# Graph layer and mixture of experts: 100 tiles of 125 nodes in place of 98 of 128, and the end of the kernel in another order

### Which function is being tuned?

```python
xn  = layernorm(x)
hw  = xn @ gnn_W                                    # "features", 12500 x 256
x   = x + segment_sum(edge_weight[:, None] * hw[dst], src, 12500) + gnn_b
xm  = layernorm(layernorm(x)) * gamma + beta        # tokens of the experts
logits = xm @ Wr + br                               # 8 experts
top2, gate = softmax over the two highest logits of a token
y   = sum over its two experts e: gate_e * (gelu(xm @ W1[e] + b1[e]) @ W2[e] + b2[e])
out = x + y
```

### Which lines change?

A tile has 125 nodes, so that 12,500 nodes make 100 full tiles and 50 pairs; a list has 18 columns. The tile of an edge is found by a multiplication and a shift in place of a shift alone. The parts are 6, 8, 8, 8, 8, 7 and 5 pairs, and 149 expert groups result in place of 147. The last step of the loop holds two expert groups, and the others go to the tail. `route` is cut into `choose`, `place` and `gates` (the softmax weights, now behind the placing). In the tail the last norms, the router and the placing stand among the first three expert groups, and six pairs' takes in place of twelve stand in front of the last part's sends. If a tile has 2,264 entries or more (before: 2,392), the kernel takes a slow path over all 1,661 columns of edges; that path is not changed in kind.

```diff
-    TILES = ceil_div(N, P)
+    R = 125
+    TILES = N // R
     PAIRS = TILES // 2
-    LAST = N - (TILES - 1) * P
+    assert TILES * R == N and TILES % 2 == 0 and TILES <= P
...
-    CPT = 19
+    CPT = 18
     CAP = CPT * P
     FREE = CAP - SL
...
-    PART_PAIRS = [6, 8, 8, 8, 7, 7, 5]
+    PART_PAIRS = [6, 8, 8, 8, 8, 7, 5]
...
-        real = 2 * (min(b * 2 * P, N) - a * 2 * P)
-        return (real + NE * (GT - 1)) // GT
+        return (2 * (b - a) * 2 * R + NE * (GT - 1)) // GT
...
-    TAIL_GROUPS = list(range(g, GROUPS))
-    RING, YR, OR = 11, 9, 12
+    TAIL_GROUPS = STEP_GROUPS[-1][2:] + list(range(g, GROUPS))
+    STEP_GROUPS[-1] = STEP_GROUPS[-1][:2]
+    RING, YR, OR = 12, 9, 12
...
-        TOKENS_AT, ROUTER_AT, COUNT_AT, ROUTED_AT = 1, 2, 5, 6
-        TAKES_FIRST = 12
+        TAILS = len(TAIL_GROUPS)
+        TAKES_FIRST = 6
         def finals_by(n):
-            return min(max(0, min((3 * n - 1) // 2, TAKES_FIRST), (3 * n - 6) // 2), PARTS[-2][0])
+            return min(max(0, min(2 * (n - 3), TAKES_FIRST)) + max(0, (n - 7) * 13 // 8), PARTS[-2][0])
         def halves(groups):
-            k = ceil_div(len(groups), 2)
+            k = min(2, ceil_div(len(groups), 2))
...
-            sp.wait_ge(s_agg, TILES)
-            for j in range(OR):
-                load_final(j)
-            store_residual(LAST_PAIR)
...
+            sp.wait_ge(s_agg, TILES)
+            for j in range(OR // 2):
+                load_final(j)
+            load_group(TAIL_GROUPS[2])
+            store_residual(LAST_PAIR)
+            load_group(TAIL_GROUPS[3])
+            for j in range(OR // 2, OR):
+                load_final(j)
             for n in range(TAILS):
                 finish_pairs(finals_by(n), finals_by(n + 1))
-                if n + 2 < TAILS:
+                if 4 <= n + 2 < TAILS:
                     load_group(TAIL_GROUPS[n + 2])
...
-                            n = LAST if j == LAST_PAIR and t == 1 else P
                             q.indirect_dma_start(
                                 out=expert_in[:, :],
-                                out_offset=bass.IndirectOffsetOnAxis(ap=slot[0:n, 2 * j + t, k:k + 1], axis=0),
-                                in_=tok_ring[0:n, ring(j) + t, :], in_offset=None,
+                                out_offset=bass.IndirectOffsetOnAxis(ap=slot[:, 2 * j + t, k:k + 1], axis=0),
+                                in_=tok_ring[0:R, ring(j) + t, :], in_offset=None,
...
-            step(v.tensor_single_scalar(word0[:, 0:n], src_raw, 9, ALU.arith_shift_right))
+            scaled = part0
+
+            step(v.tensor_scalar(scaled, src_raw, float(TILE_SCALE), None, ALU.mult))
+            step(v.tensor_single_scalar(word0[:, 0:n], scaled, TILE_SHIFT + 2, ALU.arith_shift_right))
...
-                    last = v.tensor_scalar(onehot_w[:, s * CPT + c, :], iota_row[:, :], row_f[:, u:u + 1], edge_wf[:, u:u + 1],
+                    last = v.tensor_scalar(onehot_w[:, s * CPT + c, :], iota_row[:, 0:R], row_f[:, u:u + 1], edge_wf[:, u:u + 1],
                                            ALU.is_equal, ALU.mult)
...
+                        choose(i)
+                        place(i)
+                        gates(i)
...
-            left = iter(range(TAILS))
-
-            def beside():
-
-                n = next(left)
+            last = len(PARTS) - 1
+            residual_sum(LAST_PAIR)
+            move_xT(TAIL_GROUPS[0])
+            norms(LAST_PAIR)
+            add_b2(TAIL_GROUPS[0] - 1)
+            move_xT(TAIL_GROUPS[1])
+            add_b2(TAIL_GROUPS[0])
+            scores(LAST_PAIR)
+            choose(last)
+            move_xT(TAIL_GROUPS[2])
+            place(last)
+            add_b2(TAIL_GROUPS[1])
+            gates(last)
+            assert finals_by(3) == 0
+            for n in range(3, TAILS):
                 experts(TAIL_GROUPS[n])
                 for j in range(finals_by(n), finals_by(n + 1)):
                     final(j)
-
-            residual_sum(LAST_PAIR)
-            beside()
-            norms(LAST_PAIR)
-            for _ in range(1, ROUTER_AT):
-                beside()
-            scores(LAST_PAIR)
-            route(len(PARTS) - 1, beside)
-            for _ in range(TAILS - ROUTED_AT):
-                beside()
             add_b2(GROUPS - 1)
...
-            experts(T0G)
             stds(LAST_PAIR)
-            for n in range(1, TOKENS_AT):
-                experts(TAIL_GROUPS[n])
+            experts(TAIL_GROUPS[0])
             move_tokT(LAST_PAIR)
-            for n in range(TOKENS_AT, COUNT_AT - 1):
-                experts(TAIL_GROUPS[n])
+            experts(TAIL_GROUPS[1])
             weigh(len(PARTS) - 1)
-            for n in range(COUNT_AT - 1, TAILS):
-                experts(TAIL_GROUPS[n])
+            for g in TAIL_GROUPS[2:]:
+                experts(g)
...
-                    last = mm(ps[:, AGG + s, 0:D], onehot_w[:, s * CPT + c, :], gathered[:, s * CPT + c, :],
+                    last = mm(ps[0:R, AGG + s, 0:D], onehot_w[:, s * CPT + c, :], gathered[:, s * CPT + c, :],
...
-            for n, g in enumerate(TAIL_GROUPS):
+            experts(TAIL_GROUPS[0])
+            expert_T(TAIL_GROUPS[1])
+            transpose_tokens(LAST_PAIR)
+            expert_down(TAIL_GROUPS[0])
+            router(LAST_PAIR)
+            expert_up(TAIL_GROUPS[1])
+            expert_T(TAIL_GROUPS[2])
+            count(len(PARTS) - 1)
+            expert_down(TAIL_GROUPS[1])
+            expert_up(TAIL_GROUPS[2])
+            for g in TAIL_GROUPS[3:]:
                 experts(g)
-                if n + 1 == TOKENS_AT:
-                    transpose_tokens(LAST_PAIR)
-                if n + 1 == ROUTER_AT:
-                    router(LAST_PAIR)
-                if n + 1 == COUNT_AT:
-                    count(len(PARTS) - 1)
             expert_down(GROUPS - 1)
```

More of the change, by code:

```diff
@@ L99, in gnn_moe @@
     assert ROUNDS % 2 == 0 and 0 < TAIL < P
+    TILE_SCALE, TILE_SHIFT = 8389, 20
+    assert all(n * TILE_SCALE >> TILE_SHIFT == n // R for n in (0, R - 1, R, N - R, N - 1)) and R * TILE_SCALE - (1 << TILE_SHIFT) >= 16
+    assert 2 * N * (R * TILE_SCALE - (1 << TILE_SHIFT)) < 2 * R * TILE_SCALE
     NOBUCKET, NODES, EARLY = 127, 1 << 14, 2 * RC
-    assert N <= NODES - 2 * P
+    assert N <= NODES - 2 * P and NOBUCKET * R + R <= NODES
     DIGITS = 4
@@ L140, in gnn_moe @@
         g += m
-    TAIL_GROUPS = list(range(g, GROUPS))
-    RING, YR, OR = 11, 9, 12
+    TAIL_GROUPS = STEP_GROUPS[-1][2:] + list(range(g, GROUPS))
+    STEP_GROUPS[-1] = STEP_GROUPS[-1][:2]
+    RING, YR, OR = 12, 9, 12
     assert max(PART_PAIRS) + LATER + 1 <= RING
-    FREE_ROW = 2 * PART_PAIRS[-1]
-    assert PARTS[-1][0] % RING == 0 and FREE_ROW + 4 * 3 <= 2 * RING
+    FREE_ROW = 4
+    assert not {p % RING for p in range(*PARTS[-1])} & set(range(FREE_ROW // 2, FREE_ROW // 2 + 6))
     def part_of(p):
@@ L165, in gnn_moe @@
         edge_lists = nc.dram_tensor("edge_lists", [TILES * CAP, 2], f32, kind="Internal").ap()
-        residual = nc.dram_tensor("residual", [TILES * P, D], f32, kind="Internal").ap()
+        residual = nc.dram_tensor("residual", [N, D], f32, kind="Internal").ap()
         expert_in = nc.dram_tensor("expert_in", [SLOTS, D], f32, kind="Internal").ap()
@@ L175, in gnn_moe @@
         eps = sb("eps", [P, 1])
-        real_row = sb("real_row", [P, 1])
         group_ids = sb("group_ids", [1, GROUPS], i32)
-        logits = sb("logits", [P, TILES, NE])
-        slot = sb("slot", [P, TILES, 2], i32)
-        gate = sb("gate", [P, 2, TILES])
+        logits = sb("logits", [R, TILES, NE])
+        slot = sb("slot", [R, TILES, 2], i32)
+        gate = sb("gate", [R, 2, TILES])
         small0 = sb("small0", [P, 64])
-        small = sb("small", [P, 64])
+        small = sb("small", [R, 64])
         ARENA = 43840
@@ L240, in gnn_moe @@
         (eq, score, oh12, rdata, rreset, rcum, rlog) = carve(
-            sb("route", [P, MAXT * NE * 3 + KM * NE + 3 * NE * (KM + 1)]),
+            sb("route", [R, MAXT * NE * 3 + KM * NE + 3 * NE * (KM + 1)]),
             [((MAXT, NE), f32), ((MAXT, NE), f32), ((KM, NE), f32), ((NE, KM + 1), f32), ((NE * (KM + 1),), bf16),
              ((NE, KM + 1), f32), ((MAXT, NE), f32)])
[L244 to L247, removed]
+        m1, m2, pick = sb("m1", [R, MAXT]), sb("m2", [R, MAXT]), sb("pick", [R, MAXT])
+        falling = sb("falling", [R, NE])
+        rsmall = sb("rsmall", [R, 3, NE])
+        rcount = sb("rcount", [R, NE], i32)
         AGG, TOKT, LOGIT, XT, HB, YB = 0, 2, 3, 4, 5, 7
@@ L297, in gnn_moe @@
         list_rows = edge_lists.rearrange("r w -> (r w)").rearrange("(r w) -> r w", w=D)
-        x_tiles = x[0:(TILES - 1) * P, :].rearrange("(t p) d -> p t d", p=P)
-        out_tiles = out[0:(TILES - 1) * P, :].rearrange("(t p) d -> p t d", p=P)
-        res_tiles = residual.rearrange("(t p) d -> p t d", p=P)
+        x_tiles = x.rearrange("(t p) d -> p t d", p=R)
```

(104 more changed lines are left out.)

29 lines of the change are left out of this document (10 added, 19 removed).

### What did one profiled run look like?

One profiled execution on the slowest core, in us unless ns is written; L12 is line 12 of the kernel. 1 busy time (PEld: TensorE's weight loads), 2 busy tenths in 40 slices (PEclk: granted clock), 3 DMA queues, 4 the chain that ended last, 5 costly groups with the idle time before them and its releaser, 6 DMA issues.

```text
span 3436.7 us, 43551 instructions
## 1 busy us (share of the span) xinstructions
PE 2540.7 (74%) x13562; PEld 2187.5 (64%) x13562; DVE 1713.5 (50%) x4625; ACT 781.2 (23%) x1728; POOL 2336.9 (68%) x2396
## 2 busy tenths in 40 slices
PE   5888862545458776689866898679886888598894
PEld 5777762434357665578655777568775777487773
DVE  9999993343334343344443444434452444333444
ACT  3444420000012121122211222122221222123231
POOL 2333336777777777777777777777777777776477
PEclk8999986767689888899978999889998998899997
DMA  4555504444345443455534555445554555456687
GB/s 139 177 173 176 173 19 121 139 142 143 109 138 163 139 147 124 143 163 156 163 128 138 162 161 160 133 143 170 163 153 137 164 148 157 132 170 190 184 278 240
DMA packets 355716, 529.14 MB, mean 154 GB/s; under 512 B 65547, under 2 KB 279201, under 8 KB 355537
## 3 DMA queue, kind: packets, MB, share of 16 engines
q0 software_dynamic: 112288, 299.43, 29.0%
q1 hardware_dynamic: 190515, 176.17, 16.7%
q10 hardware_dynamic: 52734, 51.35, 4.5%
HBM read 379.43 MB, written 147.30 MB: 153 GB/s over the span
## 4 chain that ended last, share of the span: by engine, by line
POOL 56%; issue 25%; DVE 9%; PE 8%; DMA 1%; ACT 0%; ACTq 0%; SPq 0%; DVEq 0%; POOLq 0%
POOL U L586 49%; POOL expert_in L598 6%; PE ps L1455 3%; PE ps L1442 3%; DVE U L790 2%; DVE U L782 1%; PE ps L1392 1%; POOL U L627 1%; DVE small L733 1%; DMA U<-expert_in 1%; DVE U L700 1%; DVE U L1049 0%; DVE U L752 0%; DVE U L788 0%; DVE U L757 0%
## 5 line engine op out<-in xcount | busy, mean ns | idle before, releaser
L586 POOL DMA_INDIRECT U<-features,U x1862 | 1789.5, 961 | 573.1 <-issue 566.4
L1392 PE MATMUL ps<-U 128*128 128x256 f32 x3724 | 957.7, 423 | 630.2 <-DMA U<-features,U 630.0
L1392 PEld LDWEIGHTS ps<-U 128*128 128x128 f32 x3724 | 796.6, 216 | 779.6 <-DMA U<-features,U 649.2
L1455 PE MATMUL ps<-U 128*128 x2352 | 541.9, 384 | 21.6 <-ACT U L1230 16.8
L1442 PE MATMUL ps<-U 128*128 128x256 f32 x2352 | 534.4, 380 | 17.6 <-DVE U L947 15.7
L894 DVE TENSOR_SCALAR U<-iota_row,U 128x128 f32<-128x128 f32 x1862 | 487.9, 360 | 25.2 <-PE ps L1392 24.1
L1442 PEld LDWEIGHTS ps<-U 128*128 128x128 f32 x2352 | 447.2, 190 | 82.4 <-DVE U L947 21.8
L1455 PEld LDWEIGHTS ps<-U 128*128 128x128 f32 x2352 | 438.2, 191 | 90.6 <-issue 36.4
L1230 ACT ACTIVATE U<-ps,U 128x256 f32<-128x256 f32 x588 | 241.3, 471 | 947.6 <-PE ps L1442 947.0
L947 DVE COPY U<-ps 128x512 f32<-128x512 f32 x147 | 101.5, 690 | 620.8 <-PE ps L1282 616.6
L539 POOL DMA_INDIRECT edge_lists<-U,list_at x128 | 164.9, 1289 | 357.4 <-issue 215.4
(11 more groups left out here) (150 smaller groups left out, 1915.7 us busy)
## 6 DMA issues: line engine op xcount, KB each, us to landing
expert_in<-zeros SPq DMA_DIRECT2D x74, 512.0 KB, 6.0
U<-expert_in SPq DMA_DIRECT2D x147, 256.0 KB, 4.0
expert_out<-U ACTq DMA_DIRECT2D x147, 256.0 KB, 3.1
U<-features,U POOLq DMA_INDIRECT x1862
U<-in_b SPq DMA_DIRECT2D x147, 128.0 KB, 3.7
residual<-U SPq DMA_DIRECT2D x49, 256.0 KB, 3.8
U<-residual SPq DMA_DIRECT2D x49, 256.0 KB, 5.3
U<-in_x SPq DMA_DIRECT2D x25, 500.0 KB
```

The costliest lines, as they stand in the source:

```text
L586: q.indirect_dma_start(out=gathered[:, s * CPT + c, :], out_offset=None, in_=features[:, :], in_offset=bass.IndirectOffsetOnAxis(ap=src_ro ...
L1392: last = mm(ps[:, AGG + s, 0:D], onehot_w[:, s * CPT + c, :], gathered[:, s * CPT + c, :], start=(c == 0), stop=(c == CPT - 1))
L1455: last = mm(ps[:, YB, j * D:(j + 1) * D], hT[:, k, j * P:(j + 1) * P], W2_all[:, bass.ds(e * (KH * D) + k * D, D)], start=(k == 0), stop=( ...
```

### How long did it take before?

| | |
|---|---|
| median of 3 runs | 3444.44 us (3442.36 to 3447.04) |
| profiled execution, own time | 3438.56 us |
| span of the profiled execution | 3436.7 us |
| TensorE matmul busy | 2540.7 us (74%) |
| GpSimd busy | 2336.9 us (68%) |
| VectorE busy | 1713.5 us (50%) |
| GpSimd in the chain that ended last | 56% ("issue": 25%) |
| copy of 128x512 float32 on VectorE, mean of line 947 | 690 ns |
| one-hot of half a sorting round (line 774), in the chain | 1.39 us |

### Did it help?

Slower: a run takes 2.4% more time than it did.

| | before | after |
|---|---|---|
| median | 3445.74 us (4 runs, 3442.36 to 3447.1) | 3525.98 us (4 runs, 3524.51 to 3528.39) |
| ratio | | 1.0235, 95% interval 1.0217 to 1.0253 |
| span of the profiled execution | 3436.7 us | 3526.4 us |
| last gather issued | 3111.7 us | 3089.9 us |
| from the end of that gather to the end | 324 us | 436 us |

What follows compares the result with a forecast made beforehand. GpSimd was taken to bound the kernel, through its gathers and indirect DMAs, in the tail too. Terms -74 + 5 - 16 + 5 - 7 = -87 us gave 3357 us, range 3334 to 3384.

Steps and rivals of the forecast that it cites:

- One indirect DMA costs 1.27 us.: GpSimd, first to last gather: each indirect DMA takes 1.27 us of the span, whatever TensorE does beside it.
- the 74: GpSimd up to the last gather: 62 fewer gathers, 4 more sends, so 58 fewer indirect DMAs, saving 74 us.
- The direct transfers: Residual loads, out stores and x loads: taken as unchanged, with no term in the forecast sum.
- First stage and gathers: Up to the last gather: 58 fewer indirect DMAs save 74 us; the first stage grows by about 5 us.
- Routing earlier in the tail: Tail: tokens placed about 45 us after the last gather; about 12 of GpSimd's 28 us wait stay, -16 us.
- half of 13: Tail: GpSimd's 13 us wait for finals may go or return as a wait for answers; half taken, -7 us.
- The slow path of a full list: A list outgrowing 2,264 entries: 1,661 serial columns add 6 ms or more, some 9,800 us; chance of slower overall 0.04.

### Why was the prediction wrong?

The forecast was 3357 us, 87 us faster; the change made the kernel 80 us slower. The main cause: transfers of 125 rows are dearer than transfers of 128, in two places: the indirect ones, which the forecast priced as if they kept 128 rows, and the direct ones, for which it had no term. With both back at 128 (or cut into 112 and 13), in a kernel that keeps the tiles of 125 nodes, the 18 columns and the new tail, the time was 3357.7 us against 3440.6 of the kernel before, timed beside it.

- **"One indirect DMA costs 1.27 us."** Carried over to the sends and takes, this is the step that failed first. The price was read from DMAs of 128 rows and applied to 400 sends and takes that the change makes 125 rows long. They cost GpSimd 1.21 and 1.23 us of work in place of 0.98 and 0.97: 180 of them among the gathers took back 42 us of the 74, and the 220 in the tail cost 58 us more work (200 x 0.267 and 20 x 0.217). With 128 rows in them again, and nothing else undone, the kernel took 3482.5 us against 3526.0.
- **The direct transfers were not in the sum at all.** The forecast counted GpSimd's work in the tail and took the residual loads, out stores and x loads for unchanged, since their number and bytes hardly change. This term, put at nothing, is the second step that failed, and the larger one. Their partitions went from 128 to 125, and the issue of a residual load on the SyncE queue from a median of 0.42 us to 2.43. Expert inputs stand behind them in SyncE's program: the first one's issue began at 3133.7 us, after six loads that had been begun at 3121.3. TensorE waited 112.9 us of the tail for inputs (9.0 before), answers came late, and GpSimd waited 69 us for finals and answers (13 before). With these transfers alone made 128, or 112 and 13, partitions, the kernel took 3449.5 us; with 125 partitions in residual stores, residual loads and out stores alone put into the kernel before, 3555.7 us against 3440.6.
- **What it is about 125.** The kernel before with 120 partitions in the same transfers took 3444.6 us against 3443.6: it is not that some partitions are missing. Twelve residual loads of 262,144 bytes were issued in 8.76 us, 359 GB/s. Six of 256,000 took 11.54 us in the changed kernel, 133 GB/s or 0.37 of that, and twelve of 256,000 took 27.82 us in the kernel before with 125 partitions, 110 GB/s or 0.31; twelve of 245,760, with 120 partitions, took 10.40 us, 284 GB/s or 0.79. It looks as if a good part of the 16 DMA engines had been left out at 125. No row shows single engines, and an x load of 125 partitions, which stands alone, was issued in 0.28 us, so this is inferred from the rates: slow transfers behind which the next issue waits, and not a dear issue. The Trainium skill, DMA: Bandwidth & Descriptors, section "Why a DMA increments its semaphore by 16 and not by 1", says that a transfer is split over the largest number of engines up to 16 that divides its outermost sizes: 5 for 125, 15 for 120, 16 for 128. By that rule the rates would be 5/16, 0.31, for 125 and 15/16, 0.94, for 120; the traces agree on 125 (0.31 and 0.37) and give less for 120 (0.79).
- **First stage and gathers: right in the main.** 62 gathers fewer, and a first stage that is 1.1 us longer (I had put 5). With both back at 128 the last gather was issued at 3048.5 us against 3111.7, 63 us earlier; the forecast had 69. The missing 6 us are near what this row varies by: with only direct transfers altered, the kernel before issued its last gather at 3115.0 and 3121.0 us.
- **Routing earlier in the tail: right in kind.** I counted 45 us from the last gather to the placed tokens. In the changed kernel it was 57 us, of which 12.67 were TensorE's wait for one expert input in front of the count; with both back at 128 it was 46 us, GpSimd waited 15.9 us for it (I had 12) and 4.5 us for finals and answers (I had half of 13), and the tail took 306 us against 324 (I had 306). That this kernel's 3357.7 us meet the forecast's 3357 is in part luck: the kernel before took 3440.6 us beside it and 3444.4 where the forecast began, so the gain was 83 us and not 87.
- **The slow path of a full list**, which I named as the strongest way to a slower time, was not taken: the gathers start at 532.0 us, as before (530.9). The loss came from a place that the forecast had not listed, so its range of 3334 to 3384 us and its 0.04 for slower were far too sure.

### What carries over to other kernels?

When a tile's row count changes, price again every transfer that has that count, also those whose bytes and number stay: 125 for 128 made the issue of residual loads that follow each other six times as long, while x loads that stand alone kept theirs, and an indirect transfer 0.25 us dearer; 120 cost nearly nothing. A tile may still hold 125 useful rows; pad the transfers to 128 (spare slots for scatters, any valid row for gathers, padded scratch in DRAM), or cut what cannot be padded into 112 and 13. And look at what stands behind a slow transfer in the program of the engine that issues it: the price here was paid by expert inputs that were themselves unchanged.

### What did the runs show of the hardware that I had not expected?

An indirect DMA of 125 rows makes many more packets than one of 128. The queue of GpSimd's indirect DMAs in the kernel after (packets, MB, share of the 16 engines), and then of the kernel with only the sends and takes back at 128 rows:

```profile
q0 software_dynamic: 141696, 291.85, 28.9%
```

```profile
q0 software_dynamic: 109696, 292.63, 28.5%
```

That is 32,000 packets for 400 DMAs, 80 more in each, for 0.3% fewer bytes. With 120 rows in the kernel before, the count of packets is that of 128 rows, 112,288. The extra 0.25 us of GpSimd's time goes with the extra packets; why they are made, and whether they are the cause, no run here settles.

SyncE, which here only issues transfers, can become the limit: in the tail of the changed kernel the issue of one residual load held its queue for up to 5.16 us, and the expert inputs, whose shape did not change, landed up to 13.2 us after their issue, against 6.1 us before.
